# A graph network kernel: first index loads on two queues, and one stage's VectorE arrays in PSUM

**Profile.** The page is one execution under the profiler, slowest core; times in us unless marked ns, Lnnn a source line. Parts: engine busy times, 40 slices in busy tenths (PEclk is TensorE's granted clock), DMA queues, the critical chain, the costliest instruction groups (busy, mean ns, idle before and its releaser), DMA issues.

```text
span 2845.0 us, 22474 instructions
## 1 busy us (share of the span) xinstructions
PE 994.1 (35%) x5708; PEld 713.1 (25%) x5708; DVE 1709.9 (60%) x3570; ACT 470.1 (17%) x959; POOL 1942.5 (68%) x1964
## 2 busy tenths in 40 slices
PE   0540000011155476777654333333122204333331
PEld 0540000011155344444432222222111103222120
DVE  4100000155567177777787888888888858876653
ACT  0210000000035133332222111211112101111100
POOL 4777777777710777777717775777677737777776
PEclk9975555555578577777775555555555557766665
DMA  5950000011112011111102222222122210000000
GB/s 113 246 180 13 2 2 2 9 14 13 14 16 63 21 41 41 40 27 37 39 9 64 63 62 57 63 62 62 34 48 61 46 20 6 8 7 8 8 7 9
DMA packets 186244, 116.51 MB, mean 41 GB/s; under 512 B 135202, under 2 KB 165747, under 8 KB 186162
## 3 DMA queue, kind: packets, MB, share of 16 engines
q1 hardware_dynamic: 123441, 91.04, 11.3%
q0 software_dynamic: 62720, 24.59, 6.1%
HBM read 71.94 MB, written 48.78 MB: 42 GB/s over the span
## 4 chain that ended last, share of the span: by engine, by line
POOL 40%; DVE 21%; issue 18%; PE 8%; DVEq 7%; ACT 3%; DMA 2%; SPq 1%; POOLq 0%; ACTq 0%; PEld 0%; PEldq 0%
POOL Z L418 20%; DVEq L691 7%; POOL P L418 7%; POOL aug L443 7%; POOL out L473 6%; PE banks L1248 3%; DVE turned_ L805 2%; DVE msg L980 2%; DVE msg L826 1%; PE bank L1223 1%; DVE blk L810 1%; DVE carry L817 1%; DVE banks L1024 1%; PE banks L1223 1%; DVE banks L1034 1%
## 5 line engine op out<-in xcount | busy, mean ns | idle before, releaser
L418 POOL DMA_INDIRECT P<-tab_o,i_safe x392 | 384.8, 982 | 150.4 <-issue 121.8
L418 POOL DMA_INDIRECT Z<-tab_b,i_ptr x196 | 201.6, 1028 | 187.2 <-DMA tab_b<-Z 123.0
L418 POOL DMA_INDIRECT P<-tab_r,i_safe x196 | 191.2, 975 | 121.8 <-issue 61.1
L861 DVE TENSOR_TENSOR sw<-scal,Z 128x14 f32 (+1 forms) x14 | 2.7, 192 | 446.3 <-DMA Z<-aug,i_src 446.3
L418 POOL DMA_INDIRECT Z<-tab_o,i_ptr x196 | 202.6, 1034 | 99.1 <-issue 59.4
L418 POOL DMA_INDIRECT Z<-x,i_dst x196 | 186.2, 950 | 92.8 <-issue 61.5
L1209 PE MATMUL banks<-wide 128*32 128x33 f32 x784 | 45.8, 244 | 572.0 <-DVE wide L882 572.0
L418 POOL DMA_INDIRECT Z<-aug,i_src x196 | 202.3, 1032 | 63.0 <-issue 61.0
L418 POOL DMA_INDIRECT Z<-tab_b,i_home x196 | 193.6, 988 | 59.7 <-issue 59.7
L473 POOL DMA_INDIRECT out<-P,i_out x196 | 192.3, 981 | 59.7 <-issue 59.7
L443 POOL DMA_INDIRECT aug<-trow,i_aug x196 | 187.7, 958 | 61.2 <-issue 61.2
(11 more groups left out here) (232 smaller groups left out, 3114.7 us busy)
## 6 DMA issues: line engine op xcount, KB each, us to landing
aug<-wide SPq DMA_DIRECT2D x31, 450.0 KB
dx<-x SPq DMA_DIRECT2D x40, 320.0 KB, 3.0
out<-wide SPq DMA_DIRECT2D x40, 320.0 KB, 2.3
wide<-x SPq DMA_DIRECT2D x31, 400.0 KB
wide<-etype SPq DMA_DIRECT2D x13, 896.0 KB, 4.6
tab_o<-P SPq DMA_DIRECT2D x28, 224.0 KB, 2.0
P<-tab_o,i_safe POOLq DMA_INDIRECT x392, 2.4
Z<-x,i_dst POOLq DMA_INDIRECT x196
```

The source lines that it names most:

```text
L418: nc.gpsimd.indirect_dma_start(to(t), None, table, bass.IndirectOffsetOnAxis(ap=index[:, c, t:t + 1], axis=0), bounds_check=limit, oob_is_ ...
```

**Timings so far.**

| what | value |
|---|---|
| time, median of 3 | 2850.25 us (2848.63 to 2851.98) |
| time of the profiled execution | 2846.8 us, its span 2845.0 us |
| busy: PE, DVE, ACT, POOL | 994.1, 1709.9, 470.1, 1942.5 us |
| chain that ended last | POOL 40%, DVE 21%, issue 18%, PE 8%, DVEq 7% |
| gathers x by target (L418, Z<-x,i_dst) | 196, 186.2 us busy, 92.8 us idle before them |
| gathers of aug by source (L418, Z<-aug,i_src) | 196, 202.3 us busy, 63.0 us idle before them |

**Computes.**

```python
def _gcn_conv(x, src, dst, ew, W, b):
    n = x.shape[0]
    ...
    deg = jax.ops.segment_sum(w, d, num_segments=n)
    dinv = jnp.where(deg > 0, jax.lax.rsqrt(deg), 0.0)
    norm = dinv[s] * w * dinv[d]
    xw = x @ W
    msg = xw[s] * norm[:, None]
    out = jax.ops.segment_sum(msg, d, num_segments=n)
    return out + b
...
x = _layernorm(x + _L0_gnn_ref(x, src, dst, edge_weight, L0_gnn_W, L0_gnn_b, L0_gnn_gamma, L0_gnn_beta), axis=-1)
x = _layernorm(x + _L1_gnn_ref(x, L1_gnn_weight, L1_gnn_w_comp, L1_gnn_self_loop_weight, L1_gnn_A1_w, L1_gnn_A1_b, L1_gnn_A2_w, L1_gnn_A2_b, L1_gnn_rel_emb, src, dst, edge_type_86), axis=-1)
x = _layernorm(x + _L2_gnn_ref(x, edge_index, edge_weight), axis=-1)
x = _layernorm(x + _L3_gnn_ref(x, edge_index, edge_weight1, edge_attr_3, edge_attr_5, L3_gnn_W), axis=-1)
```

**Change tried.**

`FIRST` becomes 4: the indices of four pairs, not two, are loaded element by element. SyncE issues those of pair 0 and ScalarE those of pairs 1 to 3, each pair with a semaphore of its own, and GpSimd waits pair by pair. In pass A the array of the messages and the two arrays turned for the scan are in PSUM banks 0 to 2. `msg2`, `P`, `gr` and `gl` stay in SBUF.

```diff
@@ -48,7 +48,7 @@
 DFIRST = {"O1": 0, "O2": 1 + PAIRS, "O3": 2 + 2 * PAIRS}
 ZW = 4 + 2 * D
 SRC, DST = 4, 4 + D
-FIRST = 2
+FIRST = 4
 DALONE = {"O1": 2, "O2": 2, "O3": 0}
 DWOVEN = range(1, 11)
 DSTEPS = DFIRST["O3"] + DALONE["O3"] + len(DWOVEN)
@@ -188,11 +188,12 @@
         G = bank[7][0:32, 0:D + 1]
 
 
...
          ends_summed, carry_out, roots_in, roots_out, indices_set, own_used, stx_free, sta_set, sta_free) = (sem(n) for n in (
...
         stx_in = [sem(f"stx_in{q}") for q in range(2)]
+        first_in = [sem(f"first_in{c}") for c in range(FIRST)]
         aug_out = [sem(f"aug_out{q}") for q in range(2)]
         (gram_done, gram_read, mean_done, vv_set, square_done, spread_in, spread_out, bn_set, table3_set) = (sem(n) for n in (
             "gram_done gram_read mean_done vv_set square_done spread_in spread_out bn_set table3_set").split())
@@ -293,14 +294,19 @@
             return v.unsqueeze(2).broadcast_to([v.shape[0], v.shape[1], n])
 
 
+        def first_targets(eng, c):
+
+            for k in (2 * c, 2 * c + 1):
+                for q in range(BLOCKS):
+                    n0 = k * CHUNK + q * BLOCK
+                    by_lane = dst[n0:n0 + BLOCK].rearrange("(t r) -> r t", r=32)
+                    eng.dma_start(i_dst[32 * q:32 * q + 32, c, TILES * (k % 2):TILES * (k % 2 + 1)], by_lane).then_inc(first_in[c], 16)
+
+
         @block.sync
         def _(sp):
             with nc.allow_non_contiguous_dma("the first pairs' targets, an element each"):
-                for k in range(2 * FIRST):
-                    for q in range(BLOCKS):
-                        n0 = k * CHUNK + q * BLOCK
-                        by_lane = dst[n0:n0 + BLOCK].rearrange("(t r) -> r t", r=32)
-                        sp.dma_start(i_dst[32 * q:32 * q + 32, k // 2, TILES * (k % 2):TILES * (k % 2 + 1)], by_lane).then_inc(first_in, 16)
+                first_targets(sp, 0)
             sp.wait_ge(padded, 1)
             sp.dma_start(bprev[0:1, 1:BLOCK], dst[0:BLOCK - 1].unsqueeze(0)).then_inc(blocks_in, 16)
             for t, a, lo, off, w in ((bdst, dst, 0, 0, 1), (bprev, dst, 1, -1, 1), (bnext, dst, 0, 1, 1), (bsrc, src, 0, 0, 1),
@@ -424,8 +430,9 @@
                 if c >= RING:
                     pool.wait_ge(gathered[name][c % RING], each * GATHER * (c // RING))
 
-            pool.wait_ge(first_in, 16 * 2 * FIRST * BLOCKS)
             for c in range(PAIRS):
+                if c < FIRST:
+                    pool.wait_ge(first_in[c], 16 * 2 * BLOCKS)
                 if c == FIRST:
                     pool.wait_ge(dst_set, 1)
                 if ZW * PT * (c + 1) > PAIRS * PT * ZW - 2 * PLANES * BLOCK >= ZW * PT * c:
@@ -491,6 +498,9 @@
             def copy(o, i):
                 return nc.scalar.activation(o, i, ACT.Copy)
 
+            with nc.allow_non_contiguous_dma("the next pairs' targets, an element each"):
+                for c in range(1, FIRST):
+                    first_targets(act, c)
             act.wait_ge(cleared, 1)
             act.wait_ge(roots_in, 1)
             nc.scalar.activation(tb, ta, ACT.Sqrt).then_inc(roots_out, 1)
@@ -799,13 +809,13 @@
             def flat(t):
                 return t[:, :, :].rearrange("p t f -> p (t f)")
 
-            def sum_in_blocks(c):
-                v.transpose(fm, flat(msg))
+            def sum_in_blocks(c, m=msg, fm=fm, fs=fs):
+                v.transpose(fm, flat(m))
                 settle()
                 v.tensor_tensor_scan(fs, two(cont, c), fm, 0.0, ALU.mult, ALU.add)
                 settle()
 
-            def sum_over_blocks(c):
+            def sum_over_blocks(c, fs=fs):
                 for q in range(BLOCKS):
                     v.tensor_copy(blk[:, q::BLOCKS], fs[32 * q:32 * q + 32, BLOCK - 1::BLOCK])
                 settle()
@@ -818,12 +828,12 @@
                 settle()
                 v.tensor_copy(run[:, 0:1], run[:, n:n + 1])
 
-            def sum_out(c):
+            def sum_out(c, m=msg, fo=fo, fs=fs):
                 for h in range(2):
                     e = slice(h * BLOCK, (h + 1) * BLOCK)
                     v.scalar_tensor_tensor(fo[:, e], two(pref, c)[:, e], carry[:, h:h + 1], fs[:, e], ALU.mult, ALU.add)
                 settle()
-                v.transpose(flat(agg), fo)
+                v.transpose(flat(m), fo)
                 settle()
 
             def sum_runs(c):
@@ -853,6 +863,9 @@
             def extra(c, k):
 
                 return Z[:, at(c), :, k].rearrange("p c t -> p (c t)")
+
+            am = bank[0][:, 0:PT * D].rearrange("p (t f) -> p t f", f=D)
+            afm, afs = (bank[k][:, 0:2 * BLOCK] for k in (1, 2))
 
             def a_round(r):
                 for j in range(RING):
@@ -865,14 +878,16 @@
                     v.tensor_tensor(lost[:, 1], trow[:, at(c), :, 0].rearrange("p c t -> p (c t)"), extra(c, 0), ALU.subtract)
                     v.tensor_tensor(msg2[:, :, :], chunk(Z, c, DST), over(col(endinv, c)), ALU.mult)
                     settle()
-                    v.tensor_tensor(msg[:, :, :], chunk(Z, c, SRC, DST), over(sw[:, :]), ALU.mult)
+                    v.tensor_tensor(am, chunk(Z, c, SRC, DST), over(sw[:, :]), ALU.mult)
                     v.tensor_tensor(lost[:, 0], lost[:, 0], lost[:, 1], ALU.mult)
                     settle()
-                    v.tensor_tensor(msg[:, :, :], msg[:, :, :], msg2[:, :, :], ALU.add)
+                    v.tensor_tensor(am, am, msg2[:, :, :], ALU.add)
                     v.tensor_tensor(col(i_safe, c), lost[:, 0], extra(c, 0), ALU.add)
                     settle()
-                    sum_runs(c)
-                    v.tensor_tensor(msg2[:, :, :], agg[:, :, :], over(col(dinv, c)), ALU.mult)
+                    sum_in_blocks(c, am, afm, afs)
+                    sum_over_blocks(c, afs)
+                    sum_out(c, am, afm, afs)
+                    v.tensor_tensor(msg2[:, :, :], am, over(col(dinv, c)), ALU.mult)
                     settle()
                     v.tensor_copy(chunk(P, c), msg2[:, :, :])
                     hold(dve, gram_used, c)
```

More of the change, by code:

```diff
@@ L188, in build @@
         G = bank[7][0:32, 0:D + 1]
-        (padded, first_in, dst_set, raw_used, rows_ready, cleared, blocks_in, consts_in, planes_set, planes_out, planes_in, masks_in, ends_scanned, ends_turned,
+        (padded, dst_set, raw_used, rows_ready, cleared, blocks_in, consts_in, planes_set, planes_out, planes_in, masks_in, ends_scanned, ends_turned,
          ends_summed, carry_out, roots_in, roots_out, indices_set, own_used, stx_free, sta_set, sta_free) = (sem(n) for n in (
-             "padded first_in dst_set raw_used rows_ready cleared blocks_in consts_in planes_set planes_out planes_in masks_in ends_scanned ends_turned "
+             "padded dst_set raw_used rows_ready cleared blocks_in consts_in planes_set planes_out planes_in masks_in ends_scanned ends_turned "
              "ends_summed carry_out roots_in roots_out indices_set own_used stx_free sta_set sta_free").split())
         stx_in = [sem(f"stx_in{q}") for q in range(2)]
+        first_in = [sem(f"first_in{c}") for c in range(FIRST)]
         aug_out = [sem(f"aug_out{q}") for q in range(2)]
```

**Predicted.** GpSimd's queue of indirect DMAs was taken to set the pace in both touched stages. Sum: 2850.25 - 25 (index loads) - 11 (PSUM) = 2814 us, 2804 to 2828 in 8 of 10 cases; 2825 if PSUM brings nothing.

**Effect.** Faster: a run takes 1.1% less time than it did.

| | before | after |
|---|---|---|
| time, median | 2851.1 us (4 runs, 2848.6 to 2860.0) | 2820.9 us (4 runs, 2814.9 to 2826.1) |
| ratio | | 0.9888, 95% interval 0.9856 to 0.9920 |
| profiled execution: time, span | 2846.8, 2845.0 us | 2814.9, 2813.2 us |

The kernel became 30.2 us faster, between 23 and 41 us by the interval. In the two profiled executions the spans differ by 31.8 us. Executions of one and the same kernel lie up to some 11 us apart here, so differences of a few us are read from the stages in the traces and not from the medians.

The account below looks back on a forecast made before the run.

Parts of the forecast that it names:

- The index loads: First pass: first gather about 3.9 us earlier, the 21.1 us wait for VectorE's indices gone; all 25 us reach the end.
- The arrays in PSUM: Aggregation stage (pass A): scan, addition and carry step keep one SBUF input, gaining 11 of 15.3 us.
- The tail of pass A: Behind pass A's last gather: a few tenths of a us lost by slower PSUM accesses.
- The way to a slower kernel: Pass A: moved operations run longer on PSUM, VectorE's chain of 21 us a pair sets the pace; 2864 us, slower 0.02.

**Why the prediction was right, and where its terms were off.**

The forecast was 2814 us (2804 to 2828); 2820.9 us were measured. Its sum had two terms. The first pass, in which GpSimd gathers x by target, was to lose 25 us, and pass A, in which it gathers the table aug by source, 11 us.

**The index loads, 25 us forecast, 24.1 in the trace.** The forecast said that GpSimd, whose indirect DMAs pace the first pass, would start 3.9 us earlier, since pair 0 needs eight loads instead of sixteen, and that four pairs of gathers would cover the 21.1 us for which it waited for VectorE's indices. The first gather moved from 10.35 to 6.44 us, the wait is gone, and the pass's last gather starts at 254.4 instead of 278.5 us. The missing 0.9 us lie in the pass itself, whose gathers now start over 248.0 us, against 247.1 without the wait. Between its 113th and 114th gather GpSimd pauses, and the pause is 0.8 us longer after the change. Its row before:

```profile
176.21 0.95 POOL L418 DMA_INDIRECT Z<-x,i_dst  x1 [2.94 <-issue]
```

And after:

```profile
152.06 0.95 POOL L424 DMA_INDIRECT Z<-x,i_dst  x1 [3.75 <-issue]
```

The earlier end of the first pass is the main cause of the measured gain: with the new index loads alone, and pass A's arrays back in SBUF, the kernel took 2824.2 us against 2853.4 in the same runs, and the first pass's last gather started 22.3 us earlier (the pause was 5.3 us there).

**The arrays in PSUM, 11 us forecast, 9.3 in the trace.** The forecast said that a gather that starts while VectorE reads two inputs from SBUF is held, and that the scan and the addition would stop doing so. Pass A went from 263.3 to 254.0 us, and with the PSUM arrays alone, started as late as before, it took 252.7 us (2841.0 against 2853.4 us for the whole). With only the scan's second input in PSUM, the gather inside the scan took 0.94 us, with only its output there 1.73 us: the reading is what counts. The mechanism was right, the size 1.7 us too large.

The traces say where the difference lies, if each gather's time above the undisturbed 0.944 us is put down to the VectorE instruction inside which it starts. The forecast took 0.79 us of holding at the scan in each of 14 pairs, "some 10" us (the product is 11.1). Before, only 9 of 13 gathers met the scan near its start, and all 13 together were held for 8.0 us; 9 gathers in the addition were held for another 2.9. Both holds, 10.9 us, are gone after the change. That this comes so near to the forecast's 11 is luck: the scan was put 2 us too high, which left 1 us for everything else, and the addition alone brought 2.9. About 1.5 us came back, a term that the forecast didn't have: once the gathers of a pair are no longer delayed, they meet VectorE's next instructions elsewhere. Holding at the copy of the result into the array `P` grew from 0.2 to 1.4 us (8 gathers) and at the two products for the Gram matrix from 4.1 to 4.3 us. Most of what remains was there before. In all, holding fell from 17.3 to 7.9 us.

**The tail of pass A** was to lose a few tenths. From the end of the last gather (0.94 us after its start) to the write of VectorE with which it releases the next stage, it took 21.5 us before (793.65 to 815.18) and 21.8 after (760.28 to 782.03). In the five other kernels that were run it took between 22.1 and 22.4 us, so a difference of 0.2 us says nothing.

**What came of the sum.** At that write the changed kernel is 33.2 us ahead, against 36 less some tenths forecast. In the profiled executions 31.8 us are left at the end, by the medians 30.2. The rest of the program, whose instructions the change leaves alone, took between 2051.4 and 2058.5 us after pass A's last gather over the profiled executions of seven kernels, and the lowest was that of the kernel before. A difference of 1 to 3 us is inside this scatter; what causes the scatter is open. By the medians the two parts add up to more than the whole: 29.2 us with the loads alone and 12.4 with the PSUM arrays alone are 41.6, against 30.2 for both. The changed kernel with all index loads on one queue gained 37.1. Each of these has several us of scatter, and the medians don't settle how large the PSUM part is; the traces give 24.1 and 9.3 us.

**The way to a slower kernel**, operations that run far longer on PSUM, did not come: the scan took 1.09 us in both places, a transposition 0.65 us in SBUF and 0.67 on PSUM.

**A part that the forecast didn't price:** the second queue. With all 32 element-wise index loads on SyncE the kernel took 2813.2 us against 2850.3 in the same runs. The gain of the loads comes from waiting pair by pair and from four pairs instead of two, not from ScalarE's queue.

**What to carry to other kernels.**

Where an engine that paces the kernel waits once for something slow to be made, count how much of its own work can be fed in another way until then: 28 more gathers at 1.25 us covered a wait of 21.1 us, and the stages behind it started as much earlier: from the last gather of the first pass to the first of pass A it was 251.8 us in both kernels. Where indirect DMAs on GpSimd pace a stage, look for gathers that are longer than the rest, and for the VectorE instruction inside which they start; read how far into it they start, since a gather that starts just before its end shows nothing. Moving one of its two inputs to PSUM costs VectorE nothing measurable here. Expect less than the sum of the holds, as the gathers then meet other instructions: here 10.9 us of holds went and 1.5 came back.

**What the runs showed of the hardware.**

- A gather is held by an instruction that has begun before it, and not by one that begins behind it. With the arrays in SBUF and only the loads changed, a gather that starts at 627.69 us, 0.04 us ahead of an operation with both array inputs in SBUF, takes 0.94 us; one that starts 0.12 us into the scan takes 1.72 us. In the kernel before, the 109 gathers of pass A that start inside no VectorE instruction take at most 0.98 us. The Trainium skill, page "SBUF — State Buffer", section "Who interferes with whom", says of VectorE's two-port modes that whichever issues first has the shared ports for the whole instruction and the other is blocked. For the gathers these rows, of instructions with two SBUF inputs, look the same. For VectorE they don't: the operation at 627.73, begun behind a gather, took 0.81 us for its two instructions, no longer than the same two in the changed kernel, ahead of their gather (605.17 us, 0.81).

```profile
624.29 1.09 DVE L815 TENSOR_TENSOR_SCAN turned_<-cont,turned_ 128x448 f32<-128x448 f32 x1 [0.19 <-issue]
624.41 1.72 POOL L424 DMA_INDIRECT Z<-aug,i_src  x1 [0.30 <-issue]
...
627.69 0.94 POOL L424 DMA_INDIRECT Z<-aug,i_src  x1 [0.30 <-issue]
627.73 0.81 DVE L834 SCALAR_TENSOR_TENSOR turned_<-pref,carry,turned_ 128x224 f32<-128x224 f32 x2
```

- A copy with a single input, from SBUF to SBUF, can hold a gather too. The copy into `P` moves 448 columns in 0.39 us, where an addition takes 0.63, and the gather that starts 0.09 us into it after the change took 1.12 us.
- The hold is shorter than what is left of the VectorE instruction. With 0.98 us left of the scan a gather took 0.79 us longer (1.73 against 0.94), with 0.46 us left of the addition 0.33 us longer.
- GpSimd pauses behind the 113th gather of the first pass in all seven kernels, for 2.9 to 5.3 us. The profile names no other engine or DMA for it. The cause is open, and it blurs comparisons of this pass by up to 2.4 us.
- Thirty-two element-wise loads of 224 elements each take 0.49 us apiece to issue on one queue (15.57 us for 32), and the first eight have landed by the time the first gather starts, at 6.60 us; on two queues, with 24 on the other, at 6.44 us.
